# Weighing two units at once, and a place of its own for every side task in each turn

## The chip, the cores and the metric

The kernel runs on one Trainium2 chip, on 8 cores that share nothing: 32 images are split into 4 for each core. The metric is device time in microseconds (us) of the slowest core. Before the change it is 235.23 us, the median of 3 runs (235.04 to 235.7).

A core has TensorE (matrix products; PE in the profile, its weight loads PEld), VectorE (DVE), ScalarE (ACT), GpSimd (POOL) and SyncE (SP), which here only starts transfers. Each engine works through its own queue in order, and they wait for each other by semaphores.

## What is computed

```python
x = x + conv3x3(sign(groupnorm(x)), sign(L0_conv_w))        # x: (32, 64, 64, 32), 32 groups = one per channel
x = x + mixer(groupnorm(x))
def mixer(x):
    x1 = local_mixer(x[..., :16])     # windows of 8 x 8 tokens, 4 heads of 4 channels
    x2 = global_mixer(x[..., 16:])    # per channel: rfft2, new amplitude and phase, irfft2, abs
    return concat([x1, x2]) @ proj_w.T + proj_b
# local_mixer, per window and head:
sim = (q * 0.5) @ k.T + pos_emb       # 64 x 64
out = softmax(sim) @ v
# global_mixer:
amp, pha = abs(fre) * amp_w + amp_b, angle(fre) * pha_w + pha_b
out = abs(irfft2(amp * cos(pha) + 1j * amp * sin(pha) + small))
```

## The kernel before, in words

**Units.** The windows of one image are handled as 16 units; a unit is 4 blocks (R) of 128 x 128 scores, two windows or heads along each side. For a unit, TensorE makes the scores (`scores`, L655 writes the turned position table into a bank of s_ps, L658 adds q times k), VectorE finds the row maxima (`find_max`, L1291) and subtracts them (`less_max`, L1300), ScalarE takes the exponent (`exps`, L897), TensorE transposes the result into the bank t_ps (`turn_probs`, L666), ScalarE copies it to probT (`take_turned`, L903), and TensorE multiplies the values by it (`weigh`, L677) into one of two o_ps banks. Behind four units ScalarE and VectorE pick the heads out of o_ps (`even_heads`, L921; `odd_heads`, L1308). Two such group results make the sums of a softmax, which are inverted (L1323) and multiplied in (`divide`).

The operands q and k have three-part bf16 splits, so that a product keeps fp32 accuracy: `take_qk` (L828) and `first_part` (L838) on ScalarE, `other_parts` on GpSimd, `blocks` (L1234) on VectorE. The blocks go to DRAM and come back as `qk_op` in another layout: three writes and ten loads per image, started by SyncE (`spread_rows`, L441 and L382 to L385). The first scores of an image wait for all its loads.

**Turns.** The program is a ramp, then a turn for each image `cur`, in which its 16 units are worked through one after another, and a closing turn. Beside the units a turn carries *side tasks*: the end of the image before (`prev`: inverse transform along y, output products, sums), the Fourier part of `cur` (invert, angle, sines, `inverse_kx`), the Fourier front part of the next image (`nxt`: `transpose_z`, `dft_rows`, `dft_cols`), and the convolution of the one behind it (`nx2`: `transpose_in`, `conv`, its means).

**What sets the order.** A hand-written table: in each engine's `turn`, a line `run(side, at(6, 0, 1), prev, ...)` puts a step behind unit 6 in the first turn, behind 0 in the two middle ones, behind 1 in the last and the closing one. A dictionary (`first`, `mid`, `side`, `last`) says where within the unit. The loop over `u` then gives each engine its fixed order. On TensorE unit u has: `first` steps, the scores of unit u + 1, `mid` steps, the transposition of unit u - 2, `side` steps, the weighing of unit u - 3, `last` steps. On VectorE: `first`, maxima, `mid`, subtraction, odd heads, `side`, `last`. On ScalarE: `first`, even heads, exponent, `side`, the copy of unit u - 2, `last`. GpSimd has a fixed list.

**Banks.** t_ps is one bank: `take_bank` lets a transposition wait until the copy of the last one is done. The two halves of a_ps are shared by all side products, m_ps by means and values. probT has two buffers; `take_turned` waits until the weighing of two units before is done.

**ScalarE's tables.** Exponent, square root, arctangent and sine each need a table, loaded when the function changes (ACT_TABLE_LOAD at the function's line: L897, L875, L880, L885).

## Time and profile before

| | before |
|---|---|
| median of 3 runs | 235.23 us (235.04 to 235.7) |
| span of the profiled execution (slowest core) | 232.7 us, cores 230.3 to 232.7 |
| TensorE busy / its weight loads | 204.7 us (88%) / 155.2 us (67%) |
| VectorE / ScalarE / GpSimd busy | 188.4 (81%) / 159.3 (68%) / 102.3 us (44%) |
| chain that ended last | TensorE 40%, VectorE 21%, ScalarE 15%, issue 9% |
| DMA | 27.33 MB, 117 GB/s mean |

The profiled execution is read by its span, from the first to the last instruction; the time of a run counts 2.5 us more around it at the median. The first maximum stands at 44.5 us: what lies before is the ramp. The four turns start there and at 87.7, 135.0 and 178.5 us; the last subtraction is over by 214.5, and the closing stretch is the rest. These stretches are called T0, T1, T2, T3 and closing below.

A busy share says how much of a stretch an engine spent in instructions. TensorE's matmuls overlap, so their busy time says less than the start times of its weight loads.

### The profile page before, as it was taken

How to read it: one execution, taken by the hardware profiler on the slowest of the kernel's cores; microseconds unless marked ns; L12 is line 12 of the kernel's file. 1: busy time of each engine (PE TensorE's matmuls, PEld its weight loads, DVE VectorE, ACT ScalarE, POOL GpSimd, SP SyncE). 2: the span in 40 equal slices, each digit the busy share in tenths (PEclk: the TensorE clock that was granted, in tenths of full speed). 3: DMA queues.
4: the chain of work that ended last, by engine and by line, in shares of the span. 5: the costliest groups of instructions: out<-in, count | busy, mean ns of one | idle time of the engine just before them, and what ended most of it. 6: DMA issues, size and time to landing. Idle time of an engine off the chain costs nothing.

```text
span 232.7 us, 5721 instructions; the slowest of 8 cores (230.3 to 232.7 us)
## 1 busy us (share of the span) xinstructions
PE 204.7 (88%) x2187; PEld 155.2 (67%) x2187; DVE 188.4 (81%) x367; ACT 159.3 (68%) x287; POOL 102.3 (44%) x164
## 2 busy tenths in 40 slices
PE   6469599577999999999999998989999899999881
PEld 1335366265866878878768777777877767878650
DVE  1035496889698999999989999999788999898872
ACT  2246735458879699998664899957769988867500
POOL 0000051887944772797092437980953380620000
PEclk9999999995899999999999999999999999999998
DMA  4995047994699950041799230408993000003003
GB/s 66 211 305 86 21 113 274 180 231 56 230 237 218 210 94 3 11 128 72 210 232 225 89 40 3 135 10 251 237 221 104 3 1 0 3 13 82 3 0 90
DMA packets 24763, 27.33 MB, mean 117 GB/s; under 512 B 14048, under 2 KB 19552, under 8 KB 24736
## 3 DMA queue, kind: packets, MB, share of 16 engines
q1 hardware_dynamic: 24128, 26.51, 47.3%
q10 hardware_dynamic: 608, 0.46, 0.8%
q8 instruction: 17, 0.28, 0.6%
q14 instruction: 10, 0.08, 0.1%
HBM read 17.78 MB, written 9.18 MB: 116 GB/s over the span
## 4 chain that ended last, share of the span: by engine, by line
PE 40%; DVE 21%; ACT 15%; issue 9%; POOL 2%; ACTq 1%; DMA 1%; DVEq 0%; POOLq 0%
PE t_ps L666 8%; PE s_ps L655 7%; PE o_ps L677 4%; DVE smax L1291 4%; DVE prob L1300 4%; ACT probT L903 3%; PE s_ps L658 3%; PE a_ps L594 3%; PE a_ps L701 2%; ACT prob L897 2%; DVE qk_blocks L1234 2%; PE a_ps L633 2%; DVE att_r L1323 2%; PE a_ps L555 2%; ACT L897 2%
## 5 line engine op out<-in xcount | busy, mean ns | idle before, releaser
L897 ACT ACTIVATE prob<-prob 128x512 f32<-128x512 f32 x64 | 40.3, 630 | 20.1 <-DVE prob L1300 19.6
L1291 DVE TENSOR_REDUCE smax<-s_ps 128x8 f32<-128x512 f32 x64 | 43.4, 678 | 4.5 <-PE s_ps L658 4.4
L903 ACT ACTIVATE probT<-t_ps 128x512 f32<-128x512 f32 x64 | 37.8, 590 | 11.8 <-PE t_ps L666 11.3
L1300 DVE TENSOR_TENSOR prob<-s_ps,smax 128x512 f32<-128x512 f32 x64 | 44.0, 688 | 1.9
L655 PE MATMUL s_ps<-c_ident,c_middle 128*128 128x128 f32 x256 | 42.1, 288 | 3.4 <-DVE prob L1300 3.2
L666 PE MATMUL t_ps<-c_ident,prob 128*128 128x128 f32 x256 | 39.8, 278 | 3.8 <-ACT probT L903 3.8
L655 PEld LDWEIGHTS s_ps<-c_ident,c_middle 128*128 128x128 f32 x256 | 28.6, 146 | 12.9 <-issue 7.4
L666 PEld LDWEIGHTS t_ps<-c_ident,prob 128*128 128x128 f32 x256 | 27.3, 143 | 6.2 <-issue 4.9
L677 PE MATMUL o_ps<-probT,v_op 128*32 128x128 f32 x512 | 27.2, 286 | 0.0
L658 PE MATMUL s_ps<-qk_op 96*128 96x128 bf16 x256 | 25.2, 221 | 0.0
L658 PEld LDWEIGHTS s_ps<-qk_op 96*128 96x128 bf16 x256 | 20.2, 99 | 0.8
L677 PEld LDWEIGHTS o_ps<-probT,v_op 128*32 128x32 f32 x512 | 10.4, 108 | 10.4 <-issue 9.2
L1020 POOL TENSOR_TENSOR rstd<-var_eps,minus_half 128x1 f32<-128x1 f32 x4 | 2.2, 555 | 31.0 <-DVE var_eps L1196 25.8
L897 ACT ACT_TABLE_LOAD x12 | 15.4, 1283 | 0.2
L708 PE MATMUL s_ps<-ones 128*128 128x512 bf16 x49 | 14.6, 436 | 1.0 <-POOL ones L1148 1.0
L1101 POOL TENSOR_TENSOR gre<-amp,sc 128x272 f32<-128x272 f32 x4 | 3.0, 759 | 27.0 <-ACT sc L885 27.0
L1323 DVE RECIPROCAL att_r<-sums_of 128x128 f32<-128x128 f32 x16 | 14.3, 920 | 0.1
L1234 DVE TENSOR_SCALAR qk_blocks<-qk_parts,c_first 128x1024 bf16<-128x1024 bf16 (+2 forms) x30 | 14.1, 522 | 0.0
L555 PE MATMUL a_ps<-xn,c_first 128*32 128x256 f32 x128 | 7.7, 382 | 3.2 <-DVE xn L1207 3.2
L1163 DVE TENSOR_REDUCE neg_mean<-m_ps 128x1 f32<-128x2 f32 x4 | 0.6, 144 | 11.7 <-PE m_ps L519 11.7
L1308 DVE SCALAR_TENSOR_TENSOR att_u<-o_ps,c_middle,att_even 128x256 f32<-128x256 f32 x16 | 7.7, 480 | 2.1 <-ACT att_even L921 1.9
L633 PE MATMUL a_ps<-c_last,gop 64*128 64x128 f32 x128 | 9.3, 284 | 0.0
(152 smaller groups left out, 405.7 us busy)
## 6 DMA issues: line engine op xcount, KB each, us to landing
qk_op<-qk_rows SPq DMA_DIRECT2D x24, 256.0 KB, 9.3
qk_rows<-qk_blocks SPq DMA_DIRECT2D x9, 512.0 KB, 3.4
qk_op<-qk_rows SPq DMA_DIRECT2D x6, 512.0 KB, 8.4
out<-out_sb SPq DMA_DIRECT2D x8, 256.0 KB, 7.6
xin<-x SPq DMA_DIRECT2D x6, 256.0 KB, 9.6
qk_op<-qk_rows SPq DMA_DIRECT2D x8, 192.0 KB, 6.5
qk_rows<-qk_blocks SPq DMA_DIRECT2D x3, 384.0 KB, 5.5
c_last<-in_last SPq DMA_DIRECT2D x1, 913.0 KB, 15.0
```

Source lines behind the costliest of these rows:

```text
L633: last = mm(A[n][:, q * P:(q + 1) * P], gop[rows, q, 1 - part:3 - part, :], inv[rows, part, :], start=part == 0, stop=part == 1)
L655: mm(o[:, r * P:(r + 1) * P], pos_turned, cs["ident"][:, :], is_transpose=True, start=r == 0, stop=False, skip_group_check=True)
L658: last = mm(o[:, r * P:(r + 1) * P], qs, ks, start=False, stop=r == R - 1, skip_group_check=True)
L666: last = nc.tensor.transpose(t_ps[:, r * P:(r + 1) * P], prob[:, u % RING, r * P:(r + 1) * P], cs["ident"][:, :])
L677: last = mm(o_ps[u // GRP % 2][32 * r:32 * r + 32, (u % GRP) * P:(u % GRP + 1) * P], v_op[:, r, u, :], probT[:, u % 2, r * P:(r + 1) * P], ...
L708: mm(s_ps[bank][:, :], ones[:, :], ones[:, :].unsqueeze(1).to_broadcast([P, 4, P]), start=True, stop=True)
L897: a(prob[:, u % RING, :], prob[:, u % RING, :], ACT.Exp).then_inc(sm["prob_ready"], 1)
L903: a(probT[:, u % 2, :], t_ps[:, :], ACT.Copy).then_inc(sm["probT_ready"], 1)
L1234: v_.tensor_scalar(qk_blocks[:, part, first:end, b, :], qk_parts[:, part % 2, columns(n)].rearrange("p (u i) -> p u i", i=TOK), cs["blocks ...
L1291: st.did(v_.tensor_reduce(smax[:, u % 2, :], seg, AX.X, ALU.max))
L1300: v_.tensor_tensor(prob[:, u % RING, :].rearrange("p (a j) -> p a j", j=TOK), seg, smax[:, b, :].unsqueeze(2).to_broadcast([P, 2 * R, TOK] ...
L1323: st.did(v_.reciprocal(att_r[:, cols], sums_of[:, cols]))
```

## The change

Three things, all in the order of the work:

1. `weigh` is called for two units behind every odd unit, no longer for one behind each; probT gets a third buffer, so that two turned units can be held.
2. Each side task has its own place in each of the five turns. A place is a letter and a unit: `f` ahead of the unit's first step, `m` between, `s` and `l` behind (`l12` is last in unit 12). GpSimd's list becomes places `p0` to `p9`. All places move, on TensorE, VectorE and ScalarE. Steps at the end of the ramp (half turns, the second normalisation, q and k of image 1, the first amplitudes) become tasks of the first turn.
3. The product that folds the values' bias into the output's bias goes to m_ps instead of o_ps, with a semaphore `bias_ready` for which the bank and the first output wait. In the ramp ScalarE fills the values' constant columns before the second image's signs.

```diff
+PROBT_BUFFERS = 3
-        probT = sb("probT", [P, 2, BANK])
+        probT = sb("probT", [P, PROBT_BUFFERS, BANK])
...
         def slots(cur):
-            return lambda first, later, last: first if cur == 0 else last if cur in (B - 1, None) else later
+            def at(places):
+                return places.split()[B if cur is None else cur]
+            return at
-        def run(side, u, i, *steps):
+        def run(tasks, place, i, step):
             if i is not None:
-                side.setdefault(u, []).extend(steps)
+                tasks.setdefault(place, []).append(step)
+        def play(tasks, place):
+            for step in tasks.get(place, []):
+                step()
...
# TensorE, turn()
-                run(side, at(6, 0, 1), prev, lambda: inverse_ky(prev))
+                run(tasks, at("s6 m1 s0 s1 m5"), prev, lambda: inverse_ky(prev))
...
                 for u in range(CH):
...
                     for i, v in behind(u - TURN_LAG - 1, prev, cur):
-                        weigh(i, v)
-                    for step in last.get(u, []):
-                        step()
+                        if v % 2 == 1:
+                            weigh(i, v - 1)
+                            weigh(i, v)
+                    play(tasks, f"l{u}")
...
-                mm(o_ps[0][:, 0:C], b_v_wide[:, :], cs["wa"][:, 0:C], start=True, stop=True).then_inc(sm["bias_done"], 1)
+                take_bank("m", "bias_ready", 1)
+                mm(m_ps[:, BIAS], b_v_wide[:, :], cs["wa"][:, 0:C], start=True, stop=True).then_inc(sm["bias_done"], 1)
...
# ScalarE
-                free(act, "pv_done", CH * i + u - 1)
-                a(probT[:, u % 2, :], t_ps[:, :], ACT.Copy).then_inc(sm["probT_ready"], 1)
+                free(act, "pv_done", CH * i + u - PROBT_BUFFERS + 1)
+                a(probT[:, (CH * i + u) % PROBT_BUFFERS, :], t_ps[:, :], ACT.Copy).then_inc(sm["probT_ready"], 1)
...
-                run(last, at(2, 0, 0), cur, lambda: angle(cur))
+                run(tasks, at("s3 l0 s1 l0 l0"), cur, lambda: angle(cur))
...
# VectorE
-                run(last, 0, cur, lambda: invert(cur, 0))
+                run(tasks, at("s2 f1 s0 s0 l0"), cur, lambda: invert(cur, 0))
```

TensorE in the last turn, at the units that have no side task. s_ps0 and s_ps1 take the scores, t_ps the transposition, o_ps the weighing. Before:

```order
L655 MATMUL s_ps0<-c_ident,c_middle 128x128 x4
L658 MATMUL s_ps0<-qk_op1 128x128 x4
L666 MATMUL t_ps<-c_ident,prob 128x128 x4
L677 MATMUL o_ps1<-probT,v_op 32x128 x4
L655 MATMUL s_ps1<-c_ident,c_middle 128x128 x4
L658 MATMUL s_ps1<-qk_op1 128x128 x4
L666 MATMUL t_ps<-c_ident,prob 128x128 x4
L677 MATMUL o_ps1<-probT,v_op 32x128 x4
```

And now (line numbers are 8 higher):

```order
L663 MATMUL s_ps0<-c_ident,c_middle 128x128 x4
L666 MATMUL s_ps0<-qk_op1 128x128 x4
L674 MATMUL t_ps<-c_ident,prob 128x128 x4
L663 MATMUL s_ps1<-c_ident,c_middle 128x128 x4
L666 MATMUL s_ps1<-qk_op1 128x128 x4
L674 MATMUL t_ps<-c_ident,prob 128x128 x4
L685 MATMUL o_ps1<-probT,v_op 32x128 x8
```

One transposition now has no weighing behind it, and the next has two.

VectorE at the start of the first turn: ri is the spectrum, neg2 and around the half turns, xn the normalised second image, den and rec the quotient's denominator and its inverse, smax and prob a unit's maximum and subtraction, qk_blocks the blocks of image 1. Before:

```order
L1256 TENSOR_SCALAR neg2<-ri 128x272
L1257 TENSOR_SCALAR around<-ri 128x272
L1207 TENSOR_SCALAR xn<-x1_1,mean1,rstd 128x64x8 x2
L1414 TENSOR_TENSOR c_last<-c_last,o_ps0 128x32
L1291 TENSOR_REDUCE smax<-s_ps0 128x8
L1300 TENSOR_TENSOR prob<-s_ps0,smax 128x512
L1263 TENSOR_SCALAR den<-den 128x272
L1266 RECIPROCAL rec<-den 128x136 x2
L1291 TENSOR_REDUCE smax<-s_ps1 128x8
L1300 TENSOR_TENSOR prob<-s_ps1,smax 128x512
L1234 TENSOR_SCALAR qk_blocks<-qk_parts,c_first 128x16x64 x2
```

And now:

```order
L1202 TENSOR_SCALAR xn<-x1_1,mean1,rstd 128x64x8 x2
L1288 TENSOR_REDUCE smax<-s_ps0 128x8
L1251 TENSOR_SCALAR neg2<-ri 128x272
L1252 TENSOR_SCALAR around<-ri 128x272
L1297 TENSOR_TENSOR prob<-s_ps0,smax 128x512
L1288 TENSOR_REDUCE smax<-s_ps1 128x8
L1297 TENSOR_TENSOR prob<-s_ps1,smax 128x512
L1408 TENSOR_TENSOR c_last<-c_last,m_ps 128x32
L1288 TENSOR_REDUCE smax<-s_ps0 128x8
L1297 TENSOR_TENSOR prob<-s_ps0,smax 128x512
L1258 TENSOR_SCALAR den<-den 128x272
L1261 RECIPROCAL rec<-den 128x136 x2
```

The inversion moves from behind unit 0 to behind unit 2, and the half turns from ahead of unit 0 into it.

ScalarE at the start of the third turn (units 32 and 33): prob is the exponent, probT the copy out of t_ps, atn the arctangent. Before:

```order
L897 ACTIVATE prob<-prob 128x512
L903 ACTIVATE probT<-t_ps 128x512
L892 ACTIVATE x2<-a_ps 128x256 x2
L880 ACT_TABLE_LOAD
L880 ACTIVATE atn<-rec 128x272
L897 ACT_TABLE_LOAD
L897 ACTIVATE prob<-prob 128x512
L903 ACTIVATE probT<-t_ps 128x512
```

And now:

```order
L900 ACTIVATE prob<-prob 128x512
L906 ACTIVATE probT<-t_ps 128x512
L841 ACTIVATE qk_parts<-qkf 128x1024
L895 ACTIVATE x2<-a_ps 128x256 x2
L900 ACTIVATE prob<-prob 128x512
L883 ACT_TABLE_LOAD
L883 ACTIVATE atn<-rec 128x272
L906 ACTIVATE probT<-t_ps 128x512
L900 ACT_TABLE_LOAD
```

The arctangent (L880, now L883) with its table load now stands between a unit's exponent and a copy, no longer behind a copy.

## Rows read from the trace of the kernel before

**Rows 1.** T0 to T3: time; busy of PE, PEld, DVE, ACT, POOL; clock, DMA share, GB/s.

```profile
44.50:87.70 43.20, 39.49 (x407) 30.84 (x408) 37.72 (x71) 34.96 (x60) 30.40 (x46) 0.92 0.81 182
87.70:135.00 47.30, 46.24 (x532) 36.84 (x530) 44.42 (x89) 37.03 (x69) 25.42 (x39) 1.00 0.48 121
135.00:178.50 43.50, 41.73 (x502) 33.78 (x501) 39.42 (x76) 35.13 (x64) 25.58 (x40) 1.00 0.52 132
178.50:214.50 36.00, 34.65 (x427) 27.60 (x426) 33.32 (x58) 29.66 (x54) 12.87 (x24) 1.00 0.07 16
```

**Rows 2.** VectorE's longest waits in T0, T2, T3: total us, times, longest.

```profile
DVE smax L1291 <- PE s_ps L658: 1.4, 1, 1.4
...
DVE ri L1246 <- ACT cos_part L870: 1.4, 1, 1.4
...
DVE smax L1291 <- PE s_ps L658: 1.8, 4, 0.8
```

**Rows 3.** Order of time (start, length; [idle before]), weight loads, bare unit of T3.

```profile
204.46 0.42 PEld L655 LDWEIGHTS s_ps<-c_ident,c_middle 128*128 128x128 f32 x4 [0.20 <-issue]
...
205.13 0.42 PEld L666 LDWEIGHTS t_ps<-c_ident,prob 128*128 128x128 f32 x4
205.71 0.16 PEld L677 LDWEIGHTS o_ps<-probT,v_op 128*32 128x32 f32 x8 [0.17 <-issue]
206.07 0.20 PEld L655 LDWEIGHTS s_ps<-c_ident,c_middle 128*128 128x128 f32 x2 [0.20 <-issue]
```

**Rows 4.** Order of time, TensorE's weight loads, closing stretch.

```profile
216.10 0.42 PEld L666 LDWEIGHTS t_ps<-c_ident,prob 128*128 128x128 f32 x4 [0.66 <-issue]
...
217.50 0.42 PEld L666 LDWEIGHTS t_ps<-c_ident,prob 128*128 128x128 f32 x4 [0.66 <-issue]
217.89 1.87 PEld L642 LDWEIGHTS a_ps<-c_last,ps_sb 128*128 128x128 f32 x16
219.82 0.38 PEld L677 LDWEIGHTS o_ps<-probT,v_op 128*32 128x32 f32 x16
220.40 0.86 PEld L688 LDWEIGHTS a_ps<-c_ident,x 128*128 128x128 f32 x8 [0.20 <-ACT x L892]
```

**Rows 5.** Order of time, VectorE, T0, behind unit 0.

```profile
47.31 0.75 DVE L1263 TENSOR_SCALAR den<-den 128x272 f32<-128x272 f32 x1 [1.43 <-POOL den L1070]
```

**Rows 6.** Order of time, TensorE's weight loads, scores of unit 4.

```profile
54.24 0.71 PEld L655 LDWEIGHTS s_ps<-c_ident,c_middle 128*128 128x128 f32 x4 [1.87 <-DMA qk_op<-qk_rows]
```

**Rows 7.** One line's transfers, T2's last two loads of that line.

```profile
L385 SPq DMA_DIRECT2D qk_op<-qk_rows x2: 580/692/805, 163.1 to 164.6; - x2
...
DMA to landing us min/median/max: 10.9/11.3/11.8
```

**Rows 8.** Order of time, TensorE's weight loads, first scores of image 3.

```profile
176.75 0.42 PEld L655 LDWEIGHTS s_ps<-c_ident,c_middle 128*128 128x128 f32 x4 [0.20 <-issue]
```

**Rows 9.** Order of time, TensorE's products, warm-up and last projection.

```profile
222.52 2.33 PE L708 MATMUL s_ps<-ones 128*128 128x512 bf16 x10
225.57 1.97 PE L701 MATMUL a_ps<-c_last,att 128*64 128x128 f32 x32 [0.72 <-DVE att L1333]
```

**Rows 10.** Order of time, ScalarE, unit 30.

```profile
131.85 1.28 ACT L875 ACT_TABLE_LOAD   x1
133.15 0.43 ACT L875 ACTIVATE amp<-ss 128x272 f32<-128x272 f32 x1
133.48 0.58 ACT L903 ACTIVATE probT<-t_ps 128x512 f32<-128x512 f32 x1
```

**Rows 11.** Groups by line and shape, ScalarE, whole span: busy us, mean ns.

```profile
L838 ACT ACTIVATE qk_parts<-qkf 128x1024 bf16<-128x1024 f32 x3 | 3.2, 1057 | 0.1
L892 ACT ACTIVATE x<-a_ps 128x256 f32<-128x256 f32 x8 | 2.8, 381 | 0.8 <-PE a_ps L642 0.8
L854 ACT ACTIVATE zs<-a_ps 128x256 f32<-128x256 f32 x8 | 2.7, 382 | 0.5 <-PE a_ps L571 0.4
L870 ACT ACTIVATE cos_part<-a_ps 128x264 f32<-128x264 f32 x4 | 1.5, 387 | 0.4 <-PE a_ps L594 0.4
```

More of the change, by code:

```diff
@@ L741, in ramp @@
                 scores(0, 0)
-                warm(4, 1)
-                project_qk(1)
             def turn(prev, cur, nxt, nx2):
-                first, mid, side, last = {}, {}, {}, {}
+                tasks = {}
                 at = slots(cur)
-                run(side, at(6, 0, 1), prev, lambda: inverse_ky(prev))
-                run(last, 1, cur, lambda: values(cur, 1))
-                run(last, at(1, 0, 0), nxt, lambda: transpose_z(nxt))
-                run(first, at(4, 5, 7), nx2, lambda: transpose_in(nx2))
@@ L770, in turn @@
-                run(last, at(12, 13, 14), cur, lambda: inverse_kx(cur, 1))
-                run(side, 15, nxt, lambda: values(nxt, 0))
-                run(side, 15, nx2, lambda: project_qk(nx2))
+                start = 0 if cur == 0 else None
+                run(tasks, at("l11 s13 l11 f14 l12"), cur, lambda: inverse_kx(cur, 0))
+                run(tasks, at("s10 m12 l10 l10 l10"), nx2, lambda: mean_of_means(nx2))
+                run(tasks, at("m0 m0 m0 m0 s9"), None if cur is not None else prev, lambda: warm(10))
@@ L773, in turn @@
+                run(tasks, at("s2 f2 s1 l0 l1"), cur, lambda: values(cur, 1))
+                run(tasks, at("s2 s3 f5 f7 f7"), nx2, lambda: transpose_in(nx2))
+                run(tasks, at("m14 m15 s15 s15 s15"), nxt, lambda: values(nxt, 0))
+                run(tasks, at("s5 s5 s5 s15 s15"), nx2, lambda: mean(nx2))
+                run(tasks, at("s9 s12 s8 l3 l3"), nxt, lambda: dft_cols(nxt, 1))
+                run(tasks, at("s9 s7 f8 f9 l15"), prev, lambda: output_att(prev, 1))
                 for u in range(CH):
-                    for step in first.get(u, []):
-                        step()
+                    play(tasks, f"f{u}")
@@ L945, in ramp @@
                 take_cosines(0)
[L946 removed]
             def turn(prev, cur, nxt, nx2):
[L949 removed]
+                tasks = {}
                 at = slots(cur)
[L951 to L954 removed]
@@ L963, in turn @@
-                run(last, 15, nxt, lambda: take_values(nxt, 0))
+                start = 0 if cur == 0 else None
+                run(tasks, at("m6 l4 l4 f12 f12"), nxt, lambda: take_u(nxt))
+                run(tasks, at("s2 m2 m3 f7 f7"), nxt, lambda: take_z(nxt))
+                run(tasks, at("f6 l5 f5 f10 f10"), nx2, lambda: sign(nx2))
+                run(tasks, at("f3 l3 f5 f0 f0"), nx2, lambda: take_image(nx2))
+                run(tasks, at("m0 f0 f0 f0 f0"), start, lambda: amplitude(0))
@@ L1379, in turn @@
-                run(side, at(2, 6, 5), nxt, lambda: blocks(nxt + 1, 1))
-                run(side, at(5, 6, 11), nxt, lambda: blocks(nxt + 1, 2))
-                run(side, at(5, 5, 2), nx2, lambda: negative_mean(nx2))
-                run(last, at(6, 6, 0), nx2, lambda: edges(nx2))
-                run(first, at(10, 8, 10), prev, lambda: finish(prev, 0))
-                run(first, at(13, 9, 12), prev, lambda: finish(prev, 1))
-                run(side, at(8, 8, 0), nx2, lambda: residual(nx2, 0))
@@ L1393, in turn @@
-                run(side, at(12, 14, 12), nx2, lambda: normalise(nx2))
-                run(last, at(14, 14, 15), cur, lambda: take_p(cur, 1))
+                start = 0 if cur == 0 else None
+                run(tasks, at("f11 f14 l9 s12 s12"), nxt, lambda: take_spectrum(nxt))
+                run(tasks, at("l12 l12 l11 l4 l4"), nx2, lambda: deviation(nx2))
+                run(tasks, at("l5 m6 m6 s5 s5"), nxt, lambda: blocks(nxt + 1, 1))
+                run(tasks, at("f0 f0 f0 f0 f0"), start, lambda: take_spectrum(0))
```

181 lines of the change are left out of this document (81 added, 100 removed).

## The prediction, made before the changed kernel was timed

> **What bounds the kernel now.** I read the page's chain first, then the stretches, the waits of each stretch, and the order of time where the change touches it. T0 to T3 are the four turns of 16 units, each from the first maximum of its first unit to that of the next turn; the closing stretch follows T3.
>
> The chain that ended last is shared by TensorE, VectorE and ScalarE; no engine owns the end. By stretch, TensorE is busy 46.24 of 47.3 us in T1 and 34.65 of 36.0 in T3, VectorE 44.42 and 33.32 [rows 1]. Both are near full, and the reader is to see how little is left between them. What limits a turn is read from VectorE's waits, since VectorE has two long instructions for every unit. Its waits of 0.2 us and more come to 4.5 us in T0, 1.9 in T1, 3.3 in T2 and 2.0 in T3; the longest of T0, T2 and T3 stand in [rows 2]. So VectorE alone asks for 38.7, 45.4, 40.2 and 34.0 us.
>
> TensorE's own need shows in the start times of its weight loads. In a bare unit of T3 the scores start at 204.46, the transpositions at 205.13, the weighing at 205.71 and the next scores at 206.07: 1.61 us, of which the weighing's 8 loads, 0.16 us long, take 0.36 from start to start, with 0.17 idle ahead of them [rows 3]. T1 is held by TensorE, with VectorE 2 us behind; T2 and T3 are looser.
>
> **The change part by part.** *Pairs.* A transposition ahead of a weighing takes 205.13 to 205.71 = 0.58; one that is followed by something else takes 217.50 to 217.89 = 0.39. Where two weighings already stand together, 16 loads take 219.82 to 220.40 = 0.58 [rows 3, 4]. Two units now cost 2 x (0.19 + 0.36) = 1.10 us for weighing, and 0.19 + 0.58 = 0.77 after: 0.33 us a pair.
>
> This is not had everywhere. t_ps is one bank, and a transposition waits until ScalarE has copied the last one. Where only a weighing lies between, transpositions start 1.40 us apart (216.10, 217.50) [rows 4]. A unit without weighing is 0.39 + 0.67 = 1.06, so TensorE waits 0.34 there and the pair gains nothing, unless a side task stands in the gap. In the new order the gap ahead of an even unit's transposition is filled for 6 pairs in T0, 8 in T1, 6 in T2 and 3 in T3, and bare for units 2, 40, 44, 50, 52, 56 and 58. TensorE saves 2.0, 2.6, 2.0 and 1.0 us. What is late next: in T1 TensorE then needs 44.7 and VectorE 45.4, so VectorE takes over.
>
> The third buffer lets ScalarE copy one unit further while the pair is held; it adds no instruction. Groups of four units end on an odd unit, so even heads, odd heads and sums start no later than now.
>
> *T0.* VectorE waits 1.43 us for den [rows 5] and inverts it before unit 1. After, units 1 and 2 stand ahead of the inversion, and the two half-turn operations, in the ramp now, stand inside unit 0. But unit 4 needs keys and queries from a transfer: TensorE waits 1.87 us, to 54.24 [rows 6], and nothing moves that. The third image's transposition and the row transform come ahead of this gate instead of behind it, and TensorE's mean granted clock, 0.92 in T0 against 1.00 in the other turns [rows 1], has those waits ahead of its fall. On the other side, GpSimd splits q and k behind the quotient now, so the first two of the three block writes of image 1 reach VectorE later (units 3 and 5), though the third does not. Bounds 0 and 4.5 (all waits); I take 2.8, nearer the upper, since the den wait goes and the gate is filled.
>
> *T1.* Bounds 0 and 1.9, VectorE's waits; I take 1.2.
>
> *T2.* A transfer bounds this one too. SP's last load of q and k, issued at 164.6, lands 11.8 us later, at 176.4 [rows 7]; the first scores of image 3 start at 176.75 [rows 8]. The margin is 0.4 us, so T2 can shorten only by that and by what comes ahead of the last blocks. There four filled pairs (1.3) and one reciprocal half that moves behind the blocks (0.9) give 2.2. Bounds 0 and 2.6; I take 1.9.
>
> *T3.* Bounds 0 and 2.0; TensorE's three pairs give 1.0, which I take.
>
> *Closing stretch.* The inverse transform along y, 217.89 to 219.82 = 1.93 us, stands between the last transposition and the last weighing [rows 4] and moves behind it. The weighing then starts at 217.50 + 1.40 = 218.90. But the ten warm-up products (2.33) [rows 9] and the residual products (220.40 to 222.52 = 2.12) [rows 4, 9] follow that transform in a row: 218.90 + 0.58 + 1.93 + 2.33 + 2.12 = 225.86, against 225.57 for the projection now, which waits 0.72 for VectorE [rows 9]. VectorE gains 0.9 and TensorE takes its place. Bounds -0.9 and +0.5; I take +0.2.
>
> The bias product goes through another bank, with one more wait ahead of the first output, which is 20 units later: nothing. In the ramp the values are filled before the second image's signs, in time that ScalarE has idle before the first q and k: nothing, at most 0.3.
>
> **Sum.** -2.8 - 1.2 - 1.9 - 1.0 + 0.2 = -6.7. The profiled execution's span is 232.7, 2.5 below the median of the runs, 235.2. With 2.5 around the span kept, 232.7 - 6.7 + 2.5 = 228.5 us.
>
> One rule is to be weighed. TensorE's busy share in T1 is 98%, that of its weight loads 36.84 of 47.3 = 78%, VectorE's 94% [rows 1]. The Trainium skill, Perfetto Trace Analysis, Identifying the Most-Contended Engine, says that matmul busy share is no measure of TensorE's headroom and that the weight loads' share is to be used. By it VectorE is the engine to relieve, and pairing the weighings is worth nothing by itself; that would strike the 1.0 of T3 and give 229.5. The rows of the bare unit speak against reading the other 22% as room: its gaps sit between kinds of products, and no other engine ends them.
>
> **The rivals.** *Packed to the bounds.* Every wait named above goes: 4.5 + 1.9 + 2.6 + 2.0 = 11.0, so 224.2 us. For it: each turn has its own places. Against it: three in-order queues over three quarters full in T1 (ScalarE 37.03 of 47.3 [rows 1]) wait for each other somewhere.
>
> *The pairs give nothing and the waits change place.* The transposition bank's 1.40 us binds in most gaps, as the side task there waits itself. Then only T0's start is left: 235.2 - 2.8 = 232.4, or 235 where T0's later blocks use it up.
>
> *Slower: ScalarE's copies held behind table changes.* A copy out of t_ps decides when TensorE may transpose again, and behind that transposition stand the next scores. Now the copy is behind a table load and its function in units 12, 30 and 46; there it starts 133.48 - 131.85 = 1.63 us after the load does [rows 10]. After, this is so in units 3, 8, 12, 30, 33 and 43: three more, 4.9 us, and 0.2 for the longer sine. A split copy (1.06), two copies of x2, two of zs (0.38 each) and two of cosines (0.39 each) also move ahead of copies: 3.4 [rows 11]. If all of it shows, 228.5 + 8.5 = 237.0. It makes the kernel slower from 6.7 us on, four fifths of it. Against it: the load takes the same ScalarE time wherever it stands, and the exponent behind it comes earlier in exchange.
>
> On that price a page differs. In the trace the square root starts 1.30 us after its load does [rows 10]. The Trainium skill, ScalarE: Activation LUTs, What ACT_TABLE_LOAD costs, gives about 2.66 us with a drain for a switch; by it three more held copies would be 4.1 us dearer, 241. The row decides, and the rival keeps its price.
>
> **How the numbers follow.** Forecast 0.52, with its own range 226 to 231.5 (from all of T1 to T3's bounds to under half of their gains). Packed 0.13. Pairs worth nothing 0.20, of which half lies within 0.3% (0.7 us, what a measurement of this kernel can tell from no change). Held copies 0.15. So faster 0.75, same 0.10, slower 0.15. The range is 224.0 to 235.8: it takes in the packed bound and leaves out most of the slower case.
>
> **What would show it.** T0 ends 2 to 4 us earlier, without the wait for den, and with TensorE's clock at 1.00. T1 is near 46, VectorE's named waits 1 us or less. In T2 the last load's landing and the first scores of image 3 stay within 1 us of each other. The weighings show as 16 loads in 0.58 us, and T3's bare gaps as transpositions 1.40 apart. The projection at the end starts 11 us after T3's end, as now, but behind products of TensorE, not behind VectorE. The forecast is wrong if T1 and T2 keep their 47 and 43 us; then I expect TensorE to wait for probT right behind a table load.

## The result

The changed kernel takes **231.88 us** (median of 4 runs, 231.41 to 232.19), against 235.46 for the kernel before in runs beside it (4 runs). The ratio is 0.984, its 95% interval 0.9805 to 0.9875. A second set, 6 runs on another occasion (`after_again`, below), gave 231.62 against 235.63, ratio 0.983 (0.9803 to 0.9858). So it is 3.6 to 4.0 us faster. Ratios compare only runs in the faster of the chip's two states. The prediction was 228.5, within 224.0 to 235.8: the direction is right, the gain about half of what was forecast (3.6 instead of 6.7). The measured time lies just above the range of the forecast case itself (226 to 231.5), and by the number alone the rival "the pairs give nothing" (232.4) came nearer; the experiments below show that its mechanism is not what happened.

The profiled execution's own time is 231.41 and its slowest core's span 229.6. The stretches of that core, to be read against [rows 1] (span 232.7):

```profile
43.41:85.62 42.21, 37.25 (x405) 30.82 (x406) 39.54 (x73) 35.67 (x62) 30.02 (x46) 0.96 0.83 188
85.62:132.54 46.92, 44.41 (x529) 36.86 (x527) 46.11 (x90) 37.44 (x69) 26.51 (x41) 1.00 0.52 127
132.54:176.69 44.15, 41.22 (x493) 34.80 (x492) 41.24 (x75) 35.35 (x64) 27.55 (x42) 0.96 0.52 130
176.69:211.50 34.81, 32.92 (x425) 28.22 (x425) 32.30 (x58) 28.41 (x53) 12.10 (x22) 1.00 0.07 17
```

The columns are as in [rows 1]. Three things are to be seen. TensorE's busy time fell in every turn, by 1.8 us in T1 (46.24 to 44.41). VectorE's rose, by 1.7 in T1 (44.42 to 46.11) and 1.8 in T2 (39.42 to 41.24), though it does the same work. And T2 on this core is longer than before, at a clock of 0.96.

The next view is the list of cores, span and mean granted clock, of after:

```profile
core 0: 224.4 us, clock 0.990
core 1: 229.6 us, clock 0.969
...
core 4: 227.7 us, clock 0.974
core 5: 225.6 us, clock 0.997
```

Before, the eight cores lay between 230.3 and 232.7; now they lie between 224.4 and 229.6. The metric is the slowest. The middle core gained 5.3 us (232.1 to 226.8), the slowest 3.1. One execution of each is little to go by here: over the 73 executions of before on record the slowest core's span is 233.8 at the median and the middle core's 231.8, over 9 of after 229.9 and 227.5. So both gained about 4 us, and the profiled execution of before was one of its quickest (only 2 of the 73 have a slowest core of 232.7 or less). By term, in us (the middle core is the median over the eight, term by term, so that its column need not add up to 5.3; T3 here ends with the maximum of unit 63, the last one):

| | forecast | slowest core | middle core |
|---|---|---|---|
| up to the first maximum, and T0 | -2.8 | 87.7 to 85.6 = -2.0 | 43.5 + 43.3 to 41.3 + 41.7 = -3.9 |
| T1 | -1.2 | 47.39 to 46.92 = -0.5 | 47.37 to 46.87 = -0.5 |
| T2 | -1.9 | 43.42 to 44.15 = +0.7 | 43.41 to 43.07 = -0.3 |
| T3 | -1.0 | 34.45 to 33.25 = -1.2 | 34.45 to 33.24 = -1.2 |
| behind it | +0.2 | -0.1 | -0.1 |

After, T1 is the same on all cores within 0.6, T3 within 0.02. T2 is 43.05 to 43.13 on six cores, at a clock of 1.00, and 44.11 and 44.16 on the two at 0.96.

The rows that answer to those of before, all of the slowest core, in order of time (start, length). The wait for den [rows 5], the scores of unit 4 behind the transfer [rows 6], and a bare pair of units in T3 [rows 3]:

```profile
48.16 0.75 DVE L1258 TENSOR_SCALAR den<-den 128x272 f32<-128x272 f32 x1 [0.31 <-POOL den L1072]
...
54.74 0.42 PEld L663 LDWEIGHTS s_ps<-c_ident,c_middle 128*128 128x128 f32 x4 [2.15 <-DMA qk_op<-qk_rows]
...
200.78 0.42 PEld L674 LDWEIGHTS t_ps<-c_ident,prob 128*128 128x128 f32 x4
201.17 0.47 PEld L663 LDWEIGHTS s_ps<-c_ident,c_middle 128*128 128x128 f32 x4
201.61 0.32 PEld L666 LDWEIGHTS s_ps<-qk_op 96*128 96x128 bf16 x4
202.19 0.43 PEld L674 LDWEIGHTS t_ps<-c_ident,prob 128*128 128x128 f32 x4 [0.26 <-issue]
202.78 0.38 PEld L685 LDWEIGHTS o_ps<-probT,v_op 128*32 128x32 f32 x16 [0.16 <-issue]
203.35 0.42 PEld L663 LDWEIGHTS s_ps<-c_ident,c_middle 128*128 128x128 f32 x4 [0.20 <-issue]
```

The wait for den fell from 1.43 to 0.31. The gate of unit 4 stands. The 16 loads of a pair take 202.78 to 203.35 = 0.57, and where nothing stands in the even unit's gap the transpositions start 202.19 - 200.78 = 1.41 apart. Both sizes are those of the forecast.

### The profile page after: what moved, and what is told of

Read it like the earlier page. It is cut to its first block, busy times and chain, and to the rows that moved or that the text cites. A ratio compares the mean times of both kernels' runs of the same rounds, so it can differ in the third digit from the quotient of the medians.

```text
span 229.6 us, 5722 instructions; the slowest of 8 cores (224.4 to 229.6 us)
## 1 busy us (share of the span) xinstructions
PE 199.7 (87%) x2187; PEld 158.3 (69%) x2187; DVE 191.4 (83%) x367; ACT 158.5 (69%) x287; POOL 102.9 (45%) x164
## 4 chain that ended last, share of the span: by engine, by line
PE 46%; DVE 24%; issue 7%; DMA 5%; ACT 4%; SPq 3%; POOL 0%; DVEq 0%; ACTq 0%; POOLq 0%
PE t_ps L674 8%; PE s_ps L663 8%; DVE smax L1288 6%; PE o_ps L685 4%; DVE prob L1297 4%; DVE qk_blocks L1229 4%; PE s_ps L666 3%; PE a_ps L709 3%; DMA qk_op<-qk_rows 3%; PE a_ps L641 3%; PE a_ps L602 2%; DMA qk_rows<-qk_blocks 2%; PE a_ps L700 2%; ACT probT L906 2%; PE a_ps L563 2%
## 5 line engine op out<-in xcount | busy, mean ns | idle before, releaser
L900 ACT ACTIVATE prob<-prob 128x512 f32<-128x512 f32 x64 | 40.2, 630 | 18.1 <-DVE prob L1297 17.5
L663 PE MATMUL s_ps<-c_ident,c_middle 128*128 128x128 f32 x256 | 41.8, 287 | 5.0 <-DVE prob L1297 3.1
L674 PE MATMUL t_ps<-c_ident,prob 128*128 128x128 f32 x256 | 40.4, 281 | 5.0 <-ACT probT L906 4.5
L674 PEld LDWEIGHTS t_ps<-c_ident,prob 128*128 128x128 f32 x256 | 28.6, 146 | 8.4 <-issue 5.6
L685 PE MATMUL o_ps<-probT,v_op 128*32 128x128 f32 x512 | 20.8, 279 | 0.3 <-ACT probT L906 0.3
L1229 DVE TENSOR_SCALAR qk_blocks<-qk_parts,c_first 128x1024 bf16<-128x1024 bf16 (+2 forms) x30 | 17.2, 622 | 0.0
L685 PEld LDWEIGHTS o_ps<-probT,v_op 128*32 128x32 f32 x512 | 12.0, 109 | 5.3 <-issue 4.5
L1081 POOL TENSOR_TENSOR rec<-ri,rec 128x272 f32<-128x272 f32 x4 | 3.1, 764 | 14.9 <-DVE rec L1261 14.9
L716 PEld LDWEIGHTS s_ps<-ones 128*128 128x128 bf16 x49 | 5.4, 122 | 5.9 <-issue 2.5
L813 ACT ACTIVATE x<-a_ps 128x512 f32<-128x512 f32 x6 | 3.6, 605 | 8.5 <-PE a_ps L520 8.5
```

Source lines behind the costliest of these rows:

```text
L663: mm(o[:, r * P:(r + 1) * P], pos_turned, cs["ident"][:, :], is_transpose=True, start=r == 0, stop=False, skip_group_check=True)
L674: last = nc.tensor.transpose(t_ps[:, r * P:(r + 1) * P], prob[:, u % RING, r * P:(r + 1) * P], cs["ident"][:, :])
L685: last = mm(o_ps[u // GRP % 2][32 * r:32 * r + 32, (u % GRP) * P:(u % GRP + 1) * P], v_op[:, r, u, :], probT[:, (CH * i + u) % PROBT_BUFFE ...
L716: mm(s_ps[bank][:, :], ones[:, :], ones[:, :].unsqueeze(1).to_broadcast([P, 4, P]), start=True, stop=True)
L900: a(prob[:, u % RING, :], prob[:, u % RING, :], ACT.Exp).then_inc(sm["prob_ready"], 1)
L1229: v_.tensor_scalar(qk_blocks[:, part, first:end, b, :], qk_parts[:, part % 2, columns(n)].rearrange("p (u i) -> p u i", i=TOK), cs["blocks ...
```

## Where the forecast gain went

VectorE's instructions of T1, grouped by line (count, busy us, mean ns), first of before, then of after:

```profile
L1234 DVE TENSOR_SCALAR qk_blocks<-qk_parts,c_first 128x1024 bf16<-128x1024 bf16 x6 | 2.6, 487 | 0.0
L1207 DVE TENSOR_SCALAR xn<-x,mean,rstd 128x512 f32<-128x512 f32 x2 | 1.0, 542 | 0.0
```

```profile
L1288 DVE TENSOR_REDUCE smax<-s_ps 128x8 f32<-128x512 f32 x17 | 11.3, 665 | 0.1
...
L1229 DVE TENSOR_SCALAR qk_blocks<-qk_parts,c_first 128x1024 bf16<-128x1024 bf16 x6 | 4.4, 775 | 0.0
L1320 DVE RECIPROCAL att_r<-sums_of 128x128 f32<-128x128 f32 x4 | 3.6, 922 | 0.0
...
L1202 DVE TENSOR_SCALAR xn<-x,mean,rstd 128x512 f32<-128x512 f32 x2 | 1.9, 1006 | 0.0
```

The same six block writes rose from 487 to 775 ns in the mean, the normalisation from 542 to 1006. The maxima (from PSUM) and the reciprocals (one f32 operand) did not change. What the slow ones have in common is seen by laying VectorE's and GpSimd's rows of one stretch of T1 in after side by side:

```profile
92.86 2.68 DVE L1229 TENSOR_SCALAR qk_blocks<-qk_parts,c_first 128x1024 bf16<-128x1024 bf16 x2
95.46 1.75 DVE L1320 RECIPROCAL att_r<-sums_of 128x128 f32<-128x128 f32 x2
```

```profile
91.94 2.14 POOL L1029 TENSOR_TENSOR qkf<-qkf,qk_parts 128x1024 f32<-128x1024 f32 x1
94.17 1.10 POOL L1010 TENSOR_SCALAR qk_parts<-qkf 128x1024 bf16<-128x1024 f32 x1
95.69 2.14 POOL L1034 TENSOR_TENSOR qk_parts<-qkf,qk_parts 128x1024 bf16<-128x1024 f32 x1 [0.43 <-DVE qk_blocks L1229]
```

The two block writes take 0.87 alone. The first ends at 94.36, 0.28 behind GpSimd's subtraction (94.08), the second at 95.54, 0.28 behind GpSimd's copy (95.26): 1.8 us of standing still, which the profile books as busy time. GpSimd's last subtraction, beside a reciprocal, costs nothing. In the kernel before, the same pair stood in time in which GpSimd waited for it:

```profile
96.50 0.87 DVE L1234 TENSOR_SCALAR qk_blocks<-qk_parts,c_first 128x1024 bf16<-128x1024 bf16 x2
```

This is what the Trainium skill, SBUF — State Buffer, Who interferes with whom, describes: the two engines share one pair of ports into SBUF, which the first to issue holds for its whole instruction; `copy`, `cast` and `tensor_scalar` of VectorE can contend for it, and so does an instruction with two SBUF inputs when GpSimd's reads SBUF. By that rule each block write beside GpSimd is held until GpSimd's instruction ends; the trace agrees, 2.68 us for two of them instead of 0.87.

In T2 one place does most of it: VectorE's two `att` products (0.42 each alone), the first beside GpSimd's last subtraction, the second beside its next product. They end at 144.75 and 145.66, again 0.28 behind GpSimd's two. In order of time, core 1 of after, VectorE, GpSimd, and TensorE behind them:

```profile
143.18 2.48 DVE L1330 TENSOR_TENSOR att<-att_u,sums_of 128x256 f32<-128x256 f32 x2
```

```profile
142.34 2.13 POOL L1034 TENSOR_TENSOR qk_parts<-qkf,qk_parts 128x1024 bf16<-128x1024 f32 x1 [0.82 <-DVE qk_blocks L1229]
144.43 0.95 POOL L1086 TENSOR_TENSOR pha<-atn,sig 128x272 f32<-128x272 f32 x1
```

```profile
147.04 0.94 PE L663 MATMUL s_ps<-c_ident,c_middle 128*128 128x128 f32 x4 [1.49 <-DVE prob L1297]
```

The next subtraction of maxima comes late, so the next scores do, and TensorE waits 1.49 us. And here the clock falls. The stretches of 1 and 2 us around that wait, core 1:

```profile
145.00:147.00 2.00, 0.56 (x4) 0.32 (x4) 1.97 (x4) 0.70 (x3) 1.84 (x3) 1.00 0.00 0
147.00:148.00 1.00, 0.96 (x7) 0.89 (x8) 1.00 (x3) 0.98 (x2) 0.83 (x3) 0.64 0.00 0
148.00:149.00 1.00, 1.00 (x8) 1.00 (x7) 0.96 (x3) 0.14 (x1) 0.84 (x3) 0.50 0.00 0
```

TensorE was busy 0.56 of 2 us, and then ran at half of its 2.4 GHz, 1.2. On core 0 the same wait stands at the same unit (busy 0.52 of 2 us) and its clock stayed at 1.00: T2 took 43.07 there, 44.16 here. The fall costs 1.1 us and comes on some cores only, while the wait, 1.48 to 1.56 us, is on all eight.

## Experiments

All were timed in 5 rounds beside the kernel before, whose medians were 235.25 to 235.65. "Step k" of a turn is the time from the maximum of its unit k to that of unit k + 1.

**1. Pairs alone, places alone.** `pairs_only` is the kernel before with

```
- weigh(i, v)
+ if v % 2 == 1: weigh(i, v - 1); weigh(i, v)
- probT, 2 buffers
+ probT, 3 buffers
```

and `places_only` is the kernel after with these lines taken back.

> The kernel before with the weighings paired and three buffers of turned probabilities, every side task where it was. Theory (the pairs relieve TensorE where the gap ahead of an even unit's transposition is filled; the rest of the gain is the places'): two of the old gaps in a turn are filled by side tasks, T1 1 us shorter, T3 0.5 to 1, T2 0.3, T0 nothing, so 233.0 to 234.5. Rival one (pairs are worth nothing without new places, as the bank of the transposition binds): 235.4 within 0.5. Rival two (the pairs are the whole of the measured 3.5 us): 232.

> The kernel after with each unit weighed alone and two buffers, all side tasks in their new places. Theory: the start of T0 (2 us) and the waits in T3 stay, T1 and T2 give their gain back, so 233 to 234.5. Rival (the pairs are the whole gain): 235.4 or more, as the new places were only made for pairs. Rival (places are the whole gain): 232.

Measured: pairs 234.06, ratio 0.9945 (0.9922 to 0.9968). Places 235.50, ratio 1.000 (0.9971 to 1.0028). Together 0.983 to 0.984. So the two are worth more together than the sum of both: 1.3 and 0 apart, 3.6 to 4.0 as one. The theory's figure held for the pairs. For the places it failed, and the figure that came is that of their first rival (235.4 or more); what that rival says, that the pairs are the whole gain, is not so. T1 of `pairs_only`, core 5, beside [rows 1]:

```profile
86.96:134.19 47.23, 45.17 (x533) 37.49 (x532) 44.35 (x89) 37.08 (x69) 25.45 (x39) 1.00 0.50 121
```

TensorE is relieved of 1.1 us, and the turn is 0.1 shorter. T2 is 0.1 shorter, T3 0.5, the closing stretch 0.3 longer. That is 0.4 of the measured 1.3; the rest lies in what comes ahead of T1 and differs from core to core, and is not explained. `places_only` reaches the first maximum 1.7 us sooner in the middle core (two half-turn instructions and the bias, 1.19 + 0.30 + 0.17 us of VectorE, no longer stand ahead of it), and gives part of it back in T0 (+0.4), T2 (+0.3) and T3 (+0.2). Its cores lie between 228.3 and 232.6, so the slowest is where it was.

**2. Two buffers.** The kernel after with `PROBT_BUFFERS = 2`, still in pairs.

> The kernel after, weighings still in pairs, with two buffers of turned probabilities. Now ScalarE's copy of an even unit waits for the pair's first weighing. Theory: the copy starts 0.3 to 0.5 us later in each even unit, and TensorE's next transposition waits for it where it is the bound (T3, part of T1): 1.5 to 4 us slower than the kernel after. Rival (no effect, as the exponent stands ahead of the copy anyway): 231.9 within 0.7.

Measured: 236.52, ratio 1.004 (1.0016 to 1.0064), 4.9 us slower than after, a little beyond the theory's range. ScalarE's waits in T2, core 0:

```profile
ACT probT L906 <- PE o_ps L685: 4.8, 5, 1.4
```

The copy of an even unit waits for the pair's first weighing, 4.8 us in T2, and holds the next exponent. T2 is 46.36 instead of 43.07, at a clock of 1.00. The third buffer, which the prediction didn't price, carries the pairs.

**3. Table changes behind the copy.** The prediction's slower rival was that ScalarE's copies are held behind table changes. `copies_first` puts four of them behind the copy:

```
- angle "s3 l0 s1 ..."   sines "s8 ..."   amplitude "... s11 ..."
+ angle "l3 l0 l1 ..."   sines "l8 ..."   amplitude "... l11 ..."
```

> The kernel after, with the table changes of units 3, 8, 33 and 43 (angle and sines of image 0, angle and amplitude of T2) put behind that unit's copy out of the transposition's bank. Theory (contention of VectorE with GpSimd took the gain): the time stays at 231.9 within 0.7, since the exponent of the next unit is held instead. Rival (held copies took it): T0 and T2 1 to 2 us shorter each, 229 to 230.

Measured: 235.43, ratio 1.0001 (0.9973 to 1.0029). Neither expectation held: it is 3.6 us slower than after. T1 is unchanged (46.5 to 47.0), T2 0.3 longer at a clock of 1.00, T0 44.3 to 48.0 instead of 41.4 to 43.7. On core 5 all of T0's loss stands in steps 8 to 12 (+0.6, 0, +1.9, +0.2, +0.4), at a clock of 1.00, which is where the sines are; the angle of unit 3 costs nothing. ScalarE there:

```profile
66.95 0.60 ACT L906 ACTIVATE probT<-t_ps 128x512 f32<-128x512 f32 x1 [2.21 <-PE t_ps L674]
67.57 1.28 ACT L888 ACT_TABLE_LOAD   x1
68.86 0.66 ACT L888 ACTIVATE sc<-arg 128x544 f32<-128x544 f32 x1
69.54 1.28 ACT L900 ACT_TABLE_LOAD   x1
```

ScalarE stands idle for 2.21 us, waiting for the transposition, with the table load queued behind the copy. In after the load and the sines stand ahead of that copy, which then has no wait. What comes behind is late: VectorE waits 2.01 us for cos_part. So a table change ahead of a copy that would wait is the better place, and for these four changes the rival is refuted.

**4. VectorE without GpSimd's split.** `narrow_split` makes GpSimd's three split instructions over 64 of 1024 columns (the rest of the remainder of q and k is left out):

```
- tt(qkf[:, :], qkf[:, :], qk_parts[:, 0, :], subtract)
+ tt(qkf[:, 0:64], qkf[:, 0:64], qk_parts[:, 0, 0:64], subtract)      # and the other two alike
```

> The kernel after with GpSimd's three instructions that split q and k made over 64 of their 1024 columns in each turn; the rest of the remainder is left out. Theory (VectorE's instructions from SBUF into SBUF stand still while one of GpSimd's runs, and VectorE sets T1): the first blocks of T1 take 0.47 us each instead of 1.50 and 1.26, T1 is 1.2 to 1.8 us shorter, T2 0.7 to 1.5, the kernel 2 to 3.5. Rival (the stalls fall into time in which VectorE has nothing to do, the order of the queues sets the turns): VectorE's busy time falls by as much, the turns change by less than 0.4.

Measured: 227.39, ratio 0.9656 (0.9621 to 0.969), 4.2 us faster than after. Core 7, T0 to T2:

```profile
39.95:79.59 39.64, 35.88 (x406) 29.36 (x406) 36.98 (x73) 35.62 (x63) 25.65 (x46) 1.00 0.85 196
79.59:124.78 45.19, 44.13 (x528) 36.77 (x526) 44.20 (x89) 37.49 (x67) 22.09 (x41) 1.00 0.53 132
124.78:166.09 41.31, 39.68 (x495) 33.43 (x494) 39.33 (x75) 35.22 (x65) 23.06 (x42) 1.00 0.55 139
```

T1 is 1.7 us shorter and T2 1.8, as much as VectorE's busy time fell (46.13 on core 0 of after to 44.20, 41.10 to 39.33). The first blocks of T1:

```profile
86.86 0.87 DVE L1230 TENSOR_SCALAR qk_blocks<-qk_parts,c_first 128x1024 bf16<-128x1024 bf16 x2
```

But GpSimd is also 2 to 4 us ahead now, with all that follows from it.

**5. The same with GpSimd held back.** `narrow_late` adds one wait ahead of the phase, so that GpSimd is as late there as in after (11.7 to 11.8 us behind T1's first maximum, 11.6 to 12.2 in after; 12.3 and 11.9 in T2). In T0 it is as late or up to 3.4 us later.

```
+ pool.wait_ge(probT_ready, 16 * (i - 1) + (3 if i == 1 else 1))      # behind the split of image i
```

> The kernel with GpSimd's split over 64 of 1024 columns, but GpSimd then waits ahead of the phase of each image until ScalarE has made a certain copy (unit 2 of image 0, unit 0 of images 1 and 2), so that the phase starts at about the time that it does in the kernel after. It parts what is gained by VectorE's free run from what is gained by GpSimd's earlier chain. Theory (VectorE's stalls set T1 and T2): T1 stays at 45.2 to 45.6 and T2 at 41.3 to 42, the kernel at 227.4 to 228.5. Rival (the 4.2 us came from the phase, which GpSimd reaches 4 us sooner): T1 back at 46.6, T2 at 43, the kernel 231 or more.

Measured: 227.86, ratio 0.9677 (0.9645 to 0.9709). T1 is 45.20 to 45.28 on every core: the whole gain of T1 is VectorE's free run. T2 is 42.76, against the theory's 41.3 to 42, so of the 1.8 us of T2 in `narrow_split` only 0.3 is left. The steps tell why (each column from one core at a clock of 1.00):

| | after | narrow_split | narrow_late | blocks_first | less_beside |
|---|---|---|---|---|---|
| T1 step 0 | 3.97 | 3.96 | 3.97 | 3.93 | 3.23 |
| T1 step 2 | 5.59 | 3.78 | 3.78 | 3.78 | 5.52 |
| T1 step 3 | 3.51 | 3.31 | 2.82 | 5.28 | 3.54 |
| T1 step 14 | 4.22 | 4.22 | 4.22 | 4.23 | 3.57 |
| T2 step 2 | 5.34 | 3.70 | 3.08 | 5.07 | 6.02 |
| T2 step 6 | 5.06 | 4.98 | 6.29 | 6.43 | 5.06 |

Most steps of a turn come out the same within 0.1 us from kernel to kernel, but for those with a meeting; step 0 of T1 differs by 0.6 between the cores of after. T1's step 2 holds the block writes: 5.59 - 3.78 = 1.81, what the two rows above gave. T2's step 2 holds `att` and the first blocks (1.40 instead of 0.87): 1.64 to 2.26. In `narrow_late` both meetings are gone, and its later blocks (step 6) meet GpSimd's `arg` and `z_diff` instead and take 1.44 and 0.95 us: +1.23.

**6. VectorE's blocks ahead of GpSimd's subtraction.** `blocks_first` lets GpSimd wait for the first blocks before it starts:

```
- pool.wait_ge(blocks_ready, 6 * n)        # ahead of the first subtraction
+ pool.wait_ge(blocks_ready, 6 * n + 2)
```

> The kernel after, but GpSimd waits ahead of its first subtraction of q and k until VectorE has written the first blocks, so the two no longer meet. Theory (VectorE's instructions out of and into SBUF stand still while GpSimd's run; in the kernel after the first blocks took 3.3, 2.8 and 1.4 us in T0, T1 and T2 where 0.95 is their time alone): the blocks take 0.95 us a pair in all three turns, VectorE's busy time falls by 3 to 4.5 us, T1 1 to 1.8 us shorter, and the kernel 1 to 2 us, 230 to 231, unless GpSimd's later phase is waited for (T2 most, where its first subtraction starts 3 us later). Rival (the gain was lost to ScalarE's copies behind table changes, VectorE's longer instructions stand in idle time): the blocks are shorter, the time 231.9 within 0.5 or up to 1 more.

Measured: 234.57, ratio 0.9939 (0.9909 to 0.9969), 2.7 slower than after. The blocks of T1 are at their 0.87, as expected, and step 2 of T1 gains its 1.81. But GpSimd starts its subtraction 1.9 us later (3.5 in T2), its last one now runs beside `att`, and one row of VectorE's order of time, core 7, T1, holds the price:

```profile
93.24 3.21 DVE L1329 TENSOR_TENSOR att<-att_u,sums_of 128x256 f32<-128x256 f32 x2
```

3.21 instead of 1.46 in after; step 3 is 1.77 longer. T1 is 0.8 longer and T2 1.5. Taking away one meeting made another.

**7. Two steps moved apart.** In `apart` T1's first blocks stand a unit earlier, and T2's first division goes from ahead of unit 3 to behind unit 4 (its second sums are by then written, so it divides by those).

```
- blocks(nxt + 1, 0) "f4 s2 m2 ..."    divide(prev, 0) "s6 m3 f3 ..."
+ blocks(nxt + 1, 0) "f4 l1 m2 ..."    divide(prev, 0) "s6 m3 l4 ..."
```

> The kernel after with two steps of VectorE elsewhere: T1's first blocks one unit earlier (ahead of GpSimd's first subtraction instead of beside it), T2's first division one unit later (behind GpSimd's last subtraction). Theory: the first blocks of T1 take 0.95 instead of 2.75 us and that subtraction of GpSimd starts up to 0.9 later, T1 0.8 to 1.6 shorter; T2's first two att take 1.3 to 1.8 instead of 2.5, T2 0.3 to 0.7 shorter: 230 to 231. Rival (what a collision costs comes back at the next one, as GpSimd's queue runs all through the turn): T1 and T2 within 0.3 of the kernel after.

Measured: 233.0, ratio 0.9908 (0.9878 to 0.9939), slower than after by 1.4. The blocks of T1, core 2, met GpSimd's quotient and then its subtraction, which had started before the second one:

```profile
88.06 3.00 DVE L1229 TENSOR_SCALAR qk_blocks<-qk_parts,c_first 128x1024 bf16<-128x1024 bf16 x2
```

```profile
87.74 0.76 POOL L1081 TENSOR_TENSOR rec<-ri,rec 128x272 f32<-128x272 f32 x1 [3.72 <-DVE rec L1261]
88.46 2.32 POOL L1029 TENSOR_TENSOR qkf<-qkf,qk_parts 128x1024 f32<-128x1024 f32 x1
```

T1 is 47.4 and 47.5 on two cores, at a clock of 1.00, and 48.6 to 50.5 on the six where it fell to 0.93 to 0.97. T2 is 43.6: the second step gained nothing either.

**8. What more work of VectorE costs.** `vector_more` does one reciprocal of 0.93 us twice in T1 and in T2, each behind the first blocks.

```
+ run(tasks, at("m16 s2 m2 m16 m16"), cur, lambda: invert_sums(prev, 0, 0))
```

> The kernel after with one reciprocal of VectorE done twice in T1 (behind the first blocks) and twice in T2 (behind the first blocks of that turn), 0.93 us more of VectorE in each. It measures what a stall of that length costs. Theory: T1 0.8 to 0.95 longer (VectorE has 0.8 us idle there, in waits that it meets elsewhere), T2 0.5 to 0.95, the kernel 1.3 to 1.9. Rival (VectorE isn't what sets T1 and T2): under 0.3 in each.

Measured: 233.32, ratio 0.989 (0.985 to 0.993), 1.7 slower than after. T1's step 2 went from 5.59 to 6.58 and T1 to 47.68 on the one core whose clock stayed at 1.00; on the other seven T1 is 48.5 to 50.4 at 0.93 to 0.97, which is most of the loss. T2's step 2 is 5.36, as before (5.34): there the added 0.93 fell into the time that `att` stood still anyway. So T1 is held by VectorE, one for one. In T2 a meeting ends when GpSimd's instruction does, whatever VectorE did before.

**9. GpSimd's copy on ScalarE.** `scalar_cast` gives the middle split instruction to ScalarE.

```
- copy(qk_parts[:, 1, :], qkf[:, :])                                   # GpSimd
+ a(qk_parts[:, 1, :], qkf[:, :], ACT.Copy)                            # ScalarE, "l3 l1 l1"
```

> The kernel after with the middle one of GpSimd's three split instructions (the copy to bf16, 1.04 to 1.10 us there) made by ScalarE, behind the second copy out of the transposition's bank of that turn. The result is the same. Theory (VectorE stands still while GpSimd's instructions run): the second block of T0 and T1, 1.26 us beside that copy, takes 0.47, GpSimd reaches its last subtraction about as early; ScalarE, at 37.4 of 46.9 us in T1, has the room: T1 0.5 to 0.8 shorter, T0 and T2 0 to 0.8 shorter, the kernel 1 to 2 us faster than the kernel after, 230 to 231. Rival (ScalarE's longer queue holds exponents and copies, as when the table changes were moved): T0 and T1 each 0.5 to 1 us longer, 233.

Measured: 231.89, ratio 0.9841 (0.9806 to 0.9877), no difference from after. T1's blocks went from 2.68 to 1.90, the two `att` behind them from 1.46 to 2.44: T1 is 47.1, 0.2 longer. In T2 `att` ran free (0.76 for both) and step 2 fell to 3.08, but steps 3, 4 and 6 grew by 1.5, 0.6 and 0.5.

**10. Three of GpSimd's steps moved to where it waits.** `less_beside` leaves VectorE's order alone:

```
- amplitudes: ...; amp = amp2 * amp_w + amp_b
+ spectrum: amp = amp2 * amp_w + amp_b; ...        # where GpSimd waits for the sines
- T1: rstd; sq = ri * ri; ss = sq + sq
+ T1: sq = ri * ri; rstd; wait(xn_ready); ss = sq + sq
```

> The kernel after with three of GpSimd's steps elsewhere, VectorE's untouched and the result the same: the two instructions that scale the amplitude (0.67 us each) move from the end of the amplitudes to the head of the spectrum, where GpSimd waits for the sines; in T1 the squares come ahead of rstd, and their sum waits until VectorE has normalised. Theory (each stall of VectorE in a turn that it holds lengthens that turn by the same time): the clamp of den in T0 loses 0.46 us of stall, the sums at the start of T1 and T2 0.75 and 0.69, the normalisation in unit 14 of T1 0.94. So the step of T1's first unit goes from 3.9 to 3.2, that of its unit 14 from 4.2 to 3.3, that of T2's first from 5.6 to 4.9: T1 1.4 to 1.7 shorter, T2 0.5 to 0.7, the kernel 1.5 to 2.5 us faster than the kernel after, 229.3 to 230.4. Rival (GpSimd's later steps collide elsewhere or the spectrum comes late): the steps named shorten but others grow by as much, 231.9 within 0.7.

Measured: 231.03, ratio 0.9806 (0.976 to 0.9852). Against after's 0.983 (0.9803 to 0.9858) this is not told apart; if it is faster, it is by about 0.6 us. T1 is 45.9 on seven cores and 46.15 on one (46.4 to 47.0 in after): steps 0 and 14 shortened by 0.7 each, which is what was expected of the first. T2 lost: its step 0 gained 0.3 of the 0.7 expected, but its step 2 is 6.02, since GpSimd's split, 0.7 us later behind the turn's start, holds the first blocks longer (2.09 instead of 1.40), and the clock fell in T2 on five cores instead of two. `after_again` is the kernel after, run beside experiments 4, 7 and 8:

> The kernel after, unchanged, on the chip of the next three, so that they can be compared with it: 231.9, ratio 0.984; T0 41.4 to 41.8 us on cores whose TensorE clock stayed at 1.00 and 42.2 to 43.7 on the others.

231.62 as said. T0 was 41.5 to 42.1 on the four cores at 1.00 and 42.6 to 43.3 on the others. T2's clock fell on four cores.

**The clock in T2.** In the kernels whose `att` in T2 is free of GpSimd's last subtraction (`narrow_split`, `narrow_late`, `scalar_cast`), T2's granted clock is 1.00 on 24 of 24 cores. In before and `pairs_only` it is 1.00 on 16 of 16. In after and `after_again` it is 0.96 on 6 of 16, and each fall comes within 1 us of the end of TensorE's wait at this place (1.48 to 1.74 us on all 16). In `scalar_cast` a wait of 1.36 us is left at the same unit, and none of its 8 cores fell. So the wait precedes the fall; that it causes it is likely but rests on few cores, and why the clock falls on one core and not on the next one with the same wait is open.

## Why the prediction was half right

**Pairs.** Right in size (0.57 us for 16 loads, 1.41 between bare transpositions). In T3, where no meeting grew, the turn gained 1.2 against 1.0. That this is a gain in T3 only together with the places was not foreseen: pairs alone gave 0.5 there. In T1 the prediction took TensorE for the holder, with VectorE 2 us behind. By the Trainium skill, Perfetto Trace Analysis, Identifying the Most-Contended Engine, TensorE's headroom is judged by the busy share of its weight loads; the prediction worked out from it that pairing is worth nothing by itself, and set that aside. `pairs_only` agrees with it in T1 (-0.1 for 1.1 us less of TensorE) and not in T3 (-0.5).

**The step that failed** is "what is late next: in T1 TensorE then needs 44.7 and VectorE 45.4". It took VectorE's busy time as fixed when its instructions move. VectorE took over as said, and its waits, the 1.9 that were the bound, all went: none of 0.2 us or more is left in T1. But on the forecast's scale, time less waits, it then asked for all 46.9 instead of 45.4. Its busy time rose from 44.4 to 46.1, because the block writes (+1.7) and the normalisation (+0.9) now met GpSimd; these are durations of single rows, which overlap a little. T1's term was mis-sized by 0.7: -0.5 for -1.2.

**T2** is the term that was most wrong: -1.9 forecast, -0.3 at the full clock, +0.7 on the slowest core. It was called bounded by a transfer. The last load of q and k in after, issued at 161.93, is of this group:

```profile
L386 SPq DMA_DIRECT2D qk_op<-qk_rows x4: 580/580/581, 157.4 to 161.9; - x4
...
DMA to landing us min/median/max: 6.5/9.2/11.4
```

It lands at 173.3, and the first scores of image 3 are at 175.65: 2.3 us of slack, where the prediction said within 1 us. Nor did the transfer hold T2 before: its length is 43.4 on all eight cores, while on core 0 the last load lands at 172.9 and the first scores start at 174.36, 1.5 us later. The margin of 0.4 was that of one core. What holds T2 instead is `att` and the first blocks beside GpSimd, 2.26 us in one step by `narrow_late` (1.72 and 0.53 by their rows), and on some cores the clock that follows, 1.1 more. But with `att` and the first blocks free and GpSimd as late as in after (`narrow_late`), the later blocks meet GpSimd instead and T2 gains only 0.3; so how much of the 1.9 could be had in T2 is not settled.

**T0.** Forecast -2.8, got -2.0 on the slowest core and -3.9 in the middle. The den wait went, as said. The clock did what was hoped for on part of the cores: before, 0.92 or less on seven of eight; after, 1.00 on five (T0 41.4 to 41.8), 0.96 on the slowest (42.2), 0.92 on two (43.4 and 43.7). The first maximum comes between 40.2 and 43.4, over a wider range than before (42.2 to 44.5). What makes that differ from core to core was not tried.

**The sum** was made on one core of one execution, the slowest of an execution that was quick for this kernel (232.7, where the median of 73 is 233.8). Between two single profiles the middle core's gain (5.3) and that of the slowest (3.1) lie 2.2 us apart. Over all executions on record they are 4.3 and 3.9: the slowest core stands 2.0 us above the middle one before and 2.1 after, so a wider spread between the cores is not where the gain went. The time around the span is 1.7 to 1.9 us in every execution; the 2.5 that the prediction added held 0.7 for the quick execution, and the same difference after is 231.88 - 229.6 = 2.3.

**Its own signs.** The prediction says that it is wrong if T1 and T2 keep their 47 and 43 us. They nearly do: 46.9 in T1, and in T2 43.1 at the full clock and 44.1 or more on the two cores where it fell. Of what it then expected, TensorE waiting for probT right behind a table load, T2 has one case, 0.8 us near its start, behind the arctangent. `copies_first` puts that table load behind the copy, and T2's steps there are unchanged. So by its own test its account of T1 and T2 failed, while the start and the pairs in T3 carried the gain.

**The closing stretch** was right in its mechanism (+0.2 forecast, -0.1 measured): the projection starts at 222.51, 11.0 behind the end of T3, behind TensorE's own products, and the stretch lost nothing.

**The rivals.** "Packed to the bounds" did not come. "The pairs give nothing" is refuted, though its number (232.4) was near: the places alone gave 0, both together 3.6 to 4.0. "Held copies" is refuted by `copies_first`, and with the sign turned. The slower way that was really there, VectorE held by GpSimd, was not among them. Its price in after is up to 4.2 us by `narrow_split` and up to 3.8 by `narrow_late`: as much as the whole gain that was measured. Only in T1 (1.6) is it shown row by row.
